# Context scatters spread two to a period, and the second norm's variance from accumulated sums in a fused decoder layer

## The diff under test

The scatters are spread over one period more, two in each from period 0 on, and the pad masks and cross masks come one period later. The context load is issued earlier in SyncE's queue; the times and pads are loaded ahead of the buckets' weights, which now wait for later periods. Three VectorE steps that find each tile's bucket move from period -1 to period 0. In the mixture of experts, rows 0 to 11 lose their `bn_stats` and `bn_aggr`: the instruction that forms z16 accumulates the row's sum, ScalarE turns z16 into sum - D*z and squares it with a second accumulated sum, and VectorE forms the variance for a pair after z16 of the next row. The bias blocks of rows 8 to 15 move from ScalarE to GpSimd. Semaphore counts are adjusted to match.

```diff
-SCATTERS = (range(0, 4), range(4, 7), range(7, 10), range(10, 12), range(12, 14), range(14, 16))
+SCATTERS = (range(0, 4), range(4, 6), range(6, 8), range(8, 10), range(10, 12), range(12, 14), range(14, 16))
...
             sp.dma_start(x_sb[:, 1:4, :], x[1:4].rearrange("b s d -> s b d")).then_inc(s["x_more_in"], 16)
+            sp.dma_start(ctx_sb[:, :, :], ctx.rearrange("b s d -> s b d")).then_inc(s["ctx_in"], 16)
             sp.wait_ge(s["heads_in"], 16)
             sp.wait_ge(s["sort_in"], 48)
             sp.wait_ge(s["consts_in"], 32)
-            sp.dma_start(ctx_sb[:, :, :], ctx.rearrange("b s d -> s b d")).then_inc(s["ctx_in"], 16)
             sp.wait_ge(s["zeros_ready"], 1)
...
-            sp.wait_ge(s["buckets_ready"], 1)
-            bucket_weights(0)
-            bucket_weights(1)
             sp.wait_ge(s["pv_done"], 2)
             times_and_pads()
+            sp.wait_ge(s["buckets_ready"], 1)
+            sp.wait_ge(s["pv_done"], 3)
+            bucket_weights(0)
+            sp.wait_ge(s["pv_done"], 4)
+            bucket_weights(1)
             sp.wait_ge(s["scattered"], 16 * B)
...
                 dve.tensor_copy(slot_i[:, :], slot_f).then_inc(s["slots_ready"], 1)
+
+            def tile_buckets():
+
                 settle(dve.tensor_tensor(passed, beyond.unsqueeze(1).broadcast_to([128, 24, NBUCKET]),
                                          tile_no.unsqueeze(2).broadcast_to([128, 24, NBUCKET]), ALU.is_le))
                 settle(dve.tensor_reduce(bucket_f, passed, AX.X, ALU.add))
...
+                if p == 0:
+                    tile_buckets()
...
-                if 0 <= p - 5 < B:
-                    cross_masks(p - 5)
+                if 0 <= p - 6 < B:
+                    cross_masks(p - 6)
...
+            def squares_variance(b):
+
+                dve.wait_ge(s["squared"], b + 1)
+                dve.tensor_scalar(ve16[:, b - 1:b + 1], zsquares[:, b - 1:b + 1], float(D), EPS * D * D, ALU.mult, ALU.add)\
+                    .then_inc(s["ve_ready"], 1)
...
-                    dve.scalar_tensor_tensor(z16[:, b, :], bank[4 + b % 2][:, 0:D], gate[:, b:b + 1], y1[:, b, :],
-                                             ALU.mult, ALU.add).then_inc(s["z_ready"], 1)
-                    z_stats(b, 1)
-                    if b % 2 and b < B - 2:
+                    if b < B - 4:
+                        dve.scalar_tensor_tensor(z16[:, b, :], bank[4 + b % 2][:, 0:D], gate[:, b:b + 1], y1[:, b, :],
+                                                 ALU.mult, ALU.add, accum_out=zsum[:, b:b + 1]).then_inc(s["z_ready"], 1)
+                    else:
+                        dve.scalar_tensor_tensor(z16[:, b, :], bank[4 + b % 2][:, 0:D], gate[:, b:b + 1], y1[:, b, :],
+                                                 ALU.mult, ALU.add).then_inc(s["z_ready"], 1)
+                        z_stats(b, 1)
+                    if b % 2 == 0 and 2 <= b <= B - 4:
+                        squares_variance(b - 1)
+                    if b == B - 3:
                         pair_variance(b, 1)
...
-                if -1 <= p < 5:
+                if -1 <= p < 6:
                     for b in SCATTERS[p + 1]:
                         scatter_ctx(b)
-                if p == 4:
+                if p == 5:
                     pad_masks()
...
+            def late_block(b):
+
+                if b == B // 2:
+                    pool.wait_ge(s["crep_copied"], 1)
+                pool.tensor_scalar(cblk[:, b, :], crep[:, :], batchof[:, b:b + 1], None, ALU.mult)\
+                    .then_inc(s["late_blocks"], 1)
+
+            for b in range(B - 6, B - 2):
                 y1_row(b)
+            for b in range(B // 2, B - 2):
+                late_block(b)
...
+            for b in range(B - 2, B):
+                y1_row(b)
+                late_block(b)
...
             def less_rows(b):
 
-                act.wait_ge(s["mv_step"], 2 * B + 2 * (b // 2) + 2)
-                act.activation(z16[:, b, :], z16[:, b, :], ACT.Identity, scale=-1.0, bias=mv16[:, b, 0:1])\
+                act.wait_ge(s["z_ready"], b + 1)
+                act.activation(z16[:, b, :], z16[:, b, :], ACT.Identity, scale=-float(D), bias=zsum[:, b:b + 1])\
                    .then_inc(s["c_ready"], 1)
+
+            def row_squares(b):
+
+                act.wait_ge(s["c_ready"], b + 1)
+                if b >= 2:
+                    act.wait_ge(s["squared"], b - 1)
+                act.activation(offs[:, b % 2, :], z16[:, b, :], ACT.Square, scale=1.0 / D, accum_out=zsquares[:, b:b + 1])\
+                   .then_inc(s["squared"], 1)
...
-            for b in range(8, B):
-                bias_block(b)
             turned_picks(1)
             turned_picks_exact(1)
             gate_exps(1)
             for i in range(B // 2 - 2):
                 for b in (2 * i, 2 * i + 1):
...
+                for b in (2 * i, 2 * i + 1):
+                    row_squares(b)
...
-                pe.wait_ge(s["cblk_ready"], b + 1)
+                if b < B // 2:
+                    pe.wait_ge(s["cblk_ready"], b + 1)
+                else:
+                    pe.wait_ge(s["late_blocks"], b - B // 2 + 1)
```

More of the change, by code:

```diff
@@ L171, in decoder_kernel @@
         ve16 = sb("ve16", [128, B])
+        zsum = sb("zsum", [128, B])
+        zsquares = sb("zsquares", [128, B])
+        offs = sb("offs", [128, 2, D])
         half16 = sb("half16", [128, B])
@@ L200, in decoder_kernel @@
             buckets_ready scattered sorted_in sorted_more_in sorted_rest_in wkv_even wkv_odd srtT_done srtT_copied kvs_done kvs_copied kvs_even_stored
-            kvs_odd_stored kv_in_0 kv_in_1 kv_in_2 kv_in_3 kv_in_4 kv_in_5 kv_in_6 kv_in_7 times_in x_in x_more_in x_rest_in wqkv_in attn_w_in ctx_in xw_in
+            kvs_odd_stored kv_in_0 kv_in_1 kv_in_2 kv_in_3 kv_in_4 kv_in_5 kv_in_6 kv_in_7 times_in x_in x_more_in x_rest_in wqkv_in  ctx_in xw_in
             ffn_w_in experts_in ones_ready wq_ready w_ffq_ready bn_step veps_ready pow_done xn_ready xT_done xnT_copied
@@ L210, in decoder_kernel @@
             f_exped f_den_done f_ln_done f_rden_ready f_pv_done aT_ready f_proj_done z_ready w_ready y1_ready
-            y1T_done y1T_copied logits_done route_step shifted gexp_ready pick_ready gate_ready place_done
-            pickT_done pickT_copied picks_clear cblk_ready y1_rooted c_ready u_ready out_step last_rows pair_summed pair_rows hot_out hot_in_2 hot_in_3 hot_in_4 hot_in_5 hot_in_6 hot_in_7 xb_ready hot_done gated ffn_done out_rows""".split()
+            y1T_done y1T_copied logits_done route_step shifted gexp_ready pick_ready gate_ready late_blocks place_done
+            pickT_done pickT_copied picks_clear cblk_ready y1_rooted c_ready squared u_ready out_step last_rows pair_summed pair_rows hot_out hot_in_2 hot_in_3 hot_in_4 hot_in_5 hot_in_6 hot_in_7 xb_ready hot_done gated ffn_done out_rows""".split()
         assert len(names) == len(set(names))
@@ L281, in _ @@
             sp.dma_start(x_sb[:, 4:B, :], x[4:B].rearrange("b s d -> s b d")).then_inc(s["x_rest_in"], 16)
-            sp.dma_start(w_out_sb[:, 0, :], w_out).then_inc(s["attn_w_in"], 16)
+            sp.dma_start(w_out_sb[:, 0, :], w_out).then_inc(s["xw_in"], 16)
             def bucket_weights(i):
@@ L633, in _ @@
                 if p == B - 4:
-                    dve.wait_ge(s["xw_in"], 48)
+                    dve.wait_ge(s["xw_in"], 64)
                     dve.tensor_scalar(wq_sb[:, :], wq_sb[:, :], HD ** -0.5, None, ALU.mult)\
                        .then_inc(s["wq_ready"], 1)
-                if 0 <= p - 5 < B:
-                    cross_masks(p - 5)
+                if 0 <= p - 6 < B:
+                    cross_masks(p - 6)
                 if p in QK_PERIODS:
@@ L698, in pair_variance @@
             def pair_variance(b, k):
-                dve.wait_ge(s["st_step"], B * (k + 1) + b + 1)
+                dve.wait_ge(s["st_step"], B * (k + 1) + b + 1 - (B - 4) * k)
                 for a in (b - 1, b):
                     dve.bn_aggr(mv16[:, a, :], st16[:, a, :]).then_inc(s["mv_step"], 1)
-                dve.wait_ge(s["mv_step"], B * (k + 1) + b + 1)
+                dve.wait_ge(s["mv_step"], B * (k + 1) + b + 1 - (B - 4) * k)
                 dve.tensor_scalar(ve16[:, b - 1:b + 1], mv16[:, b - 1:b + 1, 1], EPS, None, ALU.add)\
                     .then_inc(s["ve_ready"], 1)
+            def squares_variance(b):
+                dve.wait_ge(s["squared"], b + 1)
+                dve.tensor_scalar(ve16[:, b - 1:b + 1], zsquares[:, b - 1:b + 1], float(D), EPS * D * D, ALU.mult, ALU.add)\
+                    .then_inc(s["ve_ready"], 1)
             def last_variance(b):
-                dve.wait_ge(s["st_step"], 2 * B + b + 1)
+                dve.wait_ge(s["st_step"], B + b + 5)
                 dve.bn_aggr(mv16[:, b, :], st16[:, b, :]).then_inc(s["mv_step"], 1)
-                dve.wait_ge(s["mv_step"], 2 * B + b + 1)
+                dve.wait_ge(s["mv_step"], B + b + 5)
```

(13 more changed lines are left out.)

## The computation

```python
x = x + chunked_causal_attention(layernorm(x))                      # 16 heads of 8
x = x + cross_attention(layernorm(x), ctx, times, pad, buckets)     # K, V weights chosen per ctx row by its bucket (8)
y0 = layernorm(x)
y1 = _ln(y0 + _mha(y0), g1, b1)                                     # 4 heads of 32, over the batch axis
idx = argmax(softmax(y1 @ wg)); keep = (rank within expert) < cap   # 8 experts
z  = y1 + where(keep, gate * expert_idx(y1), 0)                     # linear expert, biases b1, b2
x = x + _ln(z, g2, b2)
# _ln: (z - mean) * rsqrt(mean((z - mean)**2) + 1e-5) * g + b
```

## The kernel as it stood

| what | value |
|---|---|
| measured median | 330.23 us |
| profiled execution | 330.21 us, span 328.3 us |
| PE busy | 313.8 us (96%) |
| DVE busy | 261.0 us (79%) |
| ACT busy | 167.9 us (51%) |
| POOL busy | 126.0 us (38%) |
| scatters, POOL L845 | 16 of 1077 ns |
| GpSimd output row, POOL L915, shortest and longest in the chain of waits | 0.46 and 1.39 us |
| ScalarE row scaling, ACT L1147 | 12 of 395 ns |
| first transpose of sorted rows, PE L1388, starts | 58.54 us |
| granted TensorE clock | 0.994 |

### Profiler output for the unedited kernel

One profiled execution on the slowest core, in us unless ns is written; L12 is line 12 of the kernel. 1 busy time (PEld: TensorE's weight loads), 2 busy tenths in 40 slices (PEclk: granted clock), 3 DMA queues, 4 the chain that ended last, 5 costly groups with the idle time before them and its releaser, 6 DMA issues.

```text
span 328.3 us, 12339 instructions
## 1 busy us (share of the span) xinstructions
PE 313.8 (96%) x4780; PEld 216.8 (66%) x4780; DVE 261.0 (79%) x661; ACT 167.9 (51%) x458; POOL 126.0 (38%) x208
## 2 busy tenths in 40 slices
PE   7889999999999999999999999999999999998994
PEld 3546656666666656656566566577567769898994
DVE  6878889666667899999999998946565548879996
ACT  2234655666666645646546556464325448643331
POOL 1068554000000455564233353325600006615896
PEclk9979999999999999999999999999999999999999
DMA  4963506254572264698482000000000000124312
GB/s 116 311 189 108 198 21 188 85 134 152 159 188 98 68 162 133 171 213 213 138 205 83 3 2 2 4 5 2 0 2 4 4 0 0 42 93 162 129 33 66
DMA packets 38698, 31.89 MB, mean 97 GB/s; under 512 B 4969, under 2 KB 36209, under 8 KB 38513
## 3 DMA queue, kind: packets, MB, share of 16 engines
q1 hardware_dynamic: 36064, 27.37, 28.8%
q0 software_dynamic: 1280, 3.15, 3.8%
q10 hardware_dynamic: 1296, 0.59, 0.7%
HBM read 23.40 MB, written 7.70 MB: 95 GB/s over the span
## 4 chain that ended last, share of the span: by engine, by line
PE 75%; DVE 9%; issue 7%; POOL 5%; ACT 2%; DMA 1%; POOLq 0%; DVEq 0%; ACTq 0%
PE ps L1274 9%; PE ps L1328 9%; PE ps L1311 9%; PE ps L1284 3%; PE ps L1227 3%; PE ps L1248 3%; PE ps L1240 3%; PE ps L1361 3%; PE ps L1399 3%; PE ps L1698 2%; PE ps L1417 2%; PE ps L1437 2%; PE ps L1218 2%; PE ps L1344 2%; POOL room L913 2%
## 5 line engine op out<-in xcount | busy, mean ns | idle before, releaser
L969 ACT ACTIVATE pT<-ps 128x512 f32<-128x512 f32 x128 | 73.7, 609 | 79.1 <-PE ps L1284 79.1
L837 POOL TENSOR_TENSOR rstd<-veps,minus_half 128x1 f32<-128x1 f32 x32 | 18.6, 581 | 108.5 <-DVE veps L452 108.4
L487 DVE TENSOR_REDUCE m_pad<-ps 128x8 f32<-128x1024 f32 x32 | 39.1, 1221 | 12.9 <-PE ps L1311 12.8
L463 DVE TENSOR_TENSOR p_sb<-qk_sb,heads 128x512 f32<-128x512 f32 x64 | 45.0, 705 | 0.8 <-ACT qk_sb L984 0.4
L490 DVE TENSOR_REDUCE m_pad<-ps 128x8 f32<-128x1024 f32 x32 | 38.9, 1215 | 0.0
L1274 PE MATMUL ps<-p_sb,qk_sb 32*128 32x512 f32 x256 | 37.4, 655 | 0.0
L1311 PE MATMUL ps<-p_sb,qk_sb 32*128 32x512 f32 x256 | 36.8, 644 | 0.0
L1328 PE MATMUL ps<-pT,p_sb 128*32 128x128 f32 x1024 | 34.6, 276 | 0.2 <-issue 0.2
L1698 PE MATMUL ps<-mexp,pT 128*128 128x128 f32 x256 | 31.9, 278 | 1.2 <-DVE pT L784 1.1
L1284 PE MATMUL ps<-mT,negsel 32*128 32x128 f32 x512 | 31.7, 362 | 0.0
L1698 PEld LDWEIGHTS ps<-mexp,pT 128*128 128x128 f32 x256 | 29.9, 192 | 2.0 <-DVE pT L784 1.8
(11 more groups left out here) (203 smaller groups left out, 674.9 us busy)
## 6 DMA issues: line engine op xcount, KB each, us to landing
room<-mask_rows SPq DMA_DIRECT2D x32, 128.0 KB, 3.9
wkv_sb<-wkv SPq DMA_DIRECT2D x23, 128.0 KB
kv_sorted<-room SPq DMA_DIRECT2D x5, 512.0 KB, 3.2
w1t_sb<-w1t SPq DMA_DIRECT2D x8, 256.0 KB, 3.7
w_sb<-w SPq DMA_DIRECT2D x8, 256.0 KB, 3.8
kv_sb<-hot_rows SPq DMA_DIRECT2D x4, 512.0 KB, 5.3
ctx_sorted<-room SPq DMA_DIRECT2D x1, 1472.0 KB, 9.9
tk<-fside SPq DMA_DIRECT2D x1, 1024.0 KB
```

What stands on the lines that cost most here:

```text
L463: return dve.tensor_tensor(dst, rows.unsqueeze(1).broadcast_to([128, QUADS, S]), heads[:, 0, :].unsqueeze(2).broadcast_to([128, QUADS, S]) ...
L487: dve.tensor_reduce(m4[:, 0:2, 0:QUADS], ps[:, 0:2, :].rearrange("p g (j k) -> p g j k", j=QUADS), AX.X, ALU.max).then_inc(s["max_low"], 1)
L837: pool.tensor_tensor(rstd[:, :], veps[:, :], minus_half[:, :], ALU.pow)\
L969: act.activation(pT[:, t % 2, g, :, :], quad[4 + g], ACT.Exp).then_inc(s["exped"], 1)
```

## Expected

TensorE was taken to set the pace in the first periods and GpSimd at the end. From 330.2 us, -0.6 for the start and -0.3 for the end gave 329.3 us, range 327.2 to 331.6.

## On the chip

The kernel now needs 2.2% more time.

The changed kernel takes 337.74 us (median of nine runs, 336.39 to 342.87; the highest, over 1.5% above the fastest, is left out of the ratio) against 330.0 us of the kernel before (ten runs). The ratio is 1.0224, with a 95% interval from 1.0206 to 1.0242; 2.24% of 330.0 us is 7.4 us. The profiled execution has a span of 336.2 us against 328.3.

A forecast was written before the change was run, and what follows sets the result against it.

The forecast's parts named there:

- a forecast gain of 0.6 us: First periods: spread scatters, later pad masks and moved DVE steps, set against later last scatters, counted as -0.6 us net.
- little slack: Sorted rows, wanted at 58.54 us: last scatters leave one period later, so little slack is left; no separate size.
- the rival that it named, at 332 us: End: squares, power and VectorE wait in turn, 0.3 to 0.6 us a pair; sort 1 us late; slower given 0.28.
- The stall of the period from 46.79 us: Period 46.79 to 53.34 us takes 6.55 us, its chain through DVE; the start edits should give back about 0.6 us.
- The start: Before the period from 46.79 us: the scatter, pad mask and DVE step edits should give 0.2 us more.
- The end: Expert stage: row pace gained is mostly eaten by the later variance; one fewer stretched GpSimd operation; counted as -0.3 us.
- The bound: End: GpSimd runs without a gap from 308.87 to the last power at 324.84, operations stretched while DVE multiplies.
- The saved statistics: Twelve expert rows lose statistics and aggregates: 4 to 5 us of DVE time, PE returning only about 1 to 1.5 us.
- the ring: End: VectorE waits for ScalarE's squares, they for GpSimd's previous power, it for VectorE; 0.3 to 0.6 us a pair, five pairs.
- Bias blocks on GpSimd in idle time: Expert stage: the late bias blocks go into GpSimd time that was idle; no cost was given.

## Looking back

### Why the prediction was wrong

The kernel was forecast at 329.3 us, a little faster; it takes 337.74 us, against 330.0 before. The main cause: the last two scatters of context rows, and the masks, were moved one period later. With the scatter list and the masks' periods alone put back, the kernel takes 332.46 us, 1.0099 of the kernel before instead of 1.0224. Of these 1.25 points, about 0.7 are the scatters' (1.0224 to 1.0151 with the scatter list alone put back), clear of noise; the other 0.5 would be the masks', but the intervals of those two runs meet (1.0117 to 1.0184, 1.006 to 1.0139). What is left with both put back is, in its profile, 1.0 us at the start and 1.7 us in the end stage, less 0.5 between.

- **The later scatters were counted in a forecast gain of 0.6 us, with "little slack" left; this step failed.** The last scatter started at 48.9 us before and at 57.4 after: 6.0 us of period and 2.5 us carried along from the start. It then lands in 2.23 us and is read back in 2.90, and the first sorted transpose, at 58.5 us before, starts at 62.6. The slack before was 4.3 us (rows there at 54.3), TensorE itself comes 1.9 us later, and 8.5 less both is 2.3: TensorE waits 2.2 us for the rows. Its next products run at the slow clock: four transposes take 1.05 us that take 0.44 at full clock. From period 2 to the first sorted product the time grows from 29.4 to 32.7 us. The prediction saw the place and gave it 1 us, only in the rival that it named, at 332 us: the shift of a whole period had to be set against the slack, scatter to landing to read to transpose, and was not.

- **The stall of the period from 46.79 us, priced at 0.6 us, was given back there and lost again one period on.** That period took 6.55 us before and takes 6.0 in the changed kernel, as forecast. But the pad masks now stand ahead of GpSimd's power in the next period, in the changed kernel under TensorE's wait for the sorted rows. With the scatters in their old periods and the pad masks late, they are seen alone: the chain runs through VectorE one period later (maxima at 58.24 us, TensorE again at 59.60).

- **The start was forecast to gain 0.2 us and lost 2.5.** Two effects were not priced. The context load, 1 MB, now runs while the constants load: the last of them takes 7.18 us to land (2.6 before) and the zero rows are issued at 10.96 us instead of 7.3, so the first scatter waits for them and starts 0.65 us later. And the three steps that find the tiles' buckets were read as relief for period -1, though they were put ahead of period 0's row maxima, where VectorE had just become last: 0.85 us. TensorE then idles 2.43 us, from 25.3 to 27.8 us, and its next transpose starts 1.15 us later than before. The other 1.3 of the 2.5 us come behind it: its 32 products of the weighted sum take 1.33 us instead of 1.01. The granted clock in the stretch from 24 to 32 us is 0.79 in the changed kernel and 1.00 before, a part of it at 1.2 instead of 2.4 GHz. The kernel before has a slow stretch too, but earlier: 0.79 from 16 to 24 us, where the changed kernel has 1.00. In the run with scatters and masks put back the clock stayed at 1.00 from 24 to 32 us and period 2 started 1.5 us sooner, with about the same idle time (2.64 us). By the Trainium skill, "TensorE: Matmul & The Clock Gate", part 1, a slow clock is the default state that activity releases; the traces agree as far as the slow products stand right behind idle time, while the idle time of the last run named was followed by none. Which edit costs how much of the 2.5 us stays open: with the load put back period 2 started at 30.7 us in one profile and at 32.5 in another.

- **The cross masks' move was counted as free and cost 1.0 to 1.9 us.** By so much the stretch from the first cross tiles to the first expert product is longer than before in every profile with late masks (1.0 in the changed kernel), and by 0.1 to 0.2 in those with masks in their old periods. Nearly all of it is one group of score products that stands still on the way. The DMA share there (1.16 against 0.56 from 156 to 160 us, with the scatter list alone put back and before the change) shows that it meets full DMA engines; the last link, to TensorE's gap within a group, is argued only.

- **The end was forecast at -0.3 us and came out at +1.6.** The bound was right: GpSimd's queue sets the end, its operations stretched from 0.46 to 1.4 us and more while VectorE multiplies two arrays in SBUF (beside the same multiplication with one array in PSUM, at 295.55 us, one took 0.45). By the Trainium skill, "SBUF — State Buffer", section "Who interferes with whom", a VectorE instruction with two SBUF inputs contends with a GpSimd instruction that reads SBUF; the trace agrees. The saved statistics took 4.9 us off DVE, as counted, and none of it reached the end. What failed the sum is the ring that the forecast named only as its rival, VectorE waiting for ScalarE's squares, which wait for GpSimd's power of the pair before: VectorE waits for the squares for 3.7 us in four places. The rival sized it by GpSimd's pace, 0.3 to 0.6 us a pair, and three of the waits are near that (0.16, 0.61 and 0.69 us); the largest, 2.28 us, has another reason: ScalarE stands in its order at the second half's turned picks, which TensorE makes only after the fourth expert product. With the first pair's squares put ahead of them, that wait goes, and the end stage takes 39.6 us instead of 40.7; without the new variance path it takes 39.1. (The time of that kernel, 337.66 us, shows no gain all the same; its start varies by more.) The power of the first pair starts 12.4 us after the first expert product instead of 8.2; of these 4.2 us, 1.6 are left at the last power.

- **Bias blocks on GpSimd in idle time: right.** The first six take 3.59 us, and after the last of the eight GpSimd waits 5.97 us for the first variance.

- The rival named in the forecast, at 332 us, had two right places (the sorted rows and the ring) with sizes too small, and lacked the start and the masks. Its own terms, 0.3 to 0.6 us a pair over five pairs and 1 us for the sorted rows, make 2.5 to 4.0 us, 331.8 to 333.3 on top of the 329.3 forecast; the range, up to 331.6 us, left all of that out.

### What to carry to other kernels

Before a producer is moved a period later, follow it to its consumer: landing, store, reload, first use, and set the sum against the slack in the same trace; a shift of one 6 us period was larger here than the 4.3 us of slack. An engine that is relieved in one period is loaded in the next, so look which engine is last there, and add to any idle time of TensorE the slow products that may follow it. Work taken off an engine brought nothing here, because its result then had to come back through another engine that works in order: look first at what stands ahead of it in that engine's program.

### What was not expected of the hardware

- The same idle gap costs differently from run to run. TensorE idled 2.43 us before a transpose in the changed kernel and 2.64 us before the same one with scatters and masks put back; the stretch from 24 to 32 us has a granted clock of 0.79 in the first and of 1.00 in the second. Five of the profiles have such a gap there, of 2.4 to 2.7 us: from 30 to 32 us the granted clock is 0.50 in four of them and 1.00 in the fifth. The eight faster runs of the changed kernel spread from 336.39 to 338.40 us, those of the kernel before from 329.39 to 330.62.

The stretches (length, busy us of PE, PEld, DVE, ACT, POOL, granted clock, DMA share, GB/s), the changed kernel first, then the one with scatters and masks put back, then the kernel before, whose slow stretch lies earlier:

```profile
24.00:32.00 8.00, 5.57 (x84) 3.84 (x84) 5.63 (x12) 3.53 (x9) 4.92 (x6) 0.79 0.09 28
```

```profile
24.00:32.00 8.00, 5.36 (x108) 3.27 (x104) 6.09 (x13) 3.33 (x9) 5.88 (x7) 1.00 0.11 35
```

```profile
16.00:24.00 8.00, 6.95 (x92) 3.50 (x96) 6.81 (x19) 2.88 (x8) 4.92 (x5) 0.79 0.69 196
24.00:32.00 8.00, 8.00 (x151) 4.34 (x148) 6.27 (x11) 3.27 (x10) 6.66 (x8) 1.00 0.44 125
```

- A transfer of constants of 32 KB took 7.18 us to land beside a 1 MB load issued from another queue, and 2.6 us without it; what waited behind it in program order, not the transfer itself, was what it cost.
- TensorE stood still within a group of eight products that has no wait, in a stretch with the DMA engines full: with the scatter list alone put back the group took 2.86 us instead of 1.07, and the same group was stretched in every kernel with late masks. A transfer that the profile calls instruction starts ahead of it, in that kernel near 158.0 us, and the products go on at 160.68. Nothing here shows that they waited for it.
